# Two batches in one DRAM line and one double slot, in a cross-attention kernel

## Chip, cores and metric

The kernel runs on one core of one Trainium2 chip. The metric is the device time of one execution in microseconds (us), the median of several runs: 353.54 us over 3 runs (353.45 to 353.94) for the kernel before.

## The reference

For each of 64 batches b, `x[b]` has 512 rows of 512 numbers and `ctx[b]` 77 rows (keys) of 512 numbers, all float32:

```
scores  = x[b] @ ctx[b].T            # 512 x 77
weights = softmax(scores, axis=-1)
out[b]  = x[b] + weights @ ctx[b]    # 512 x 512
```

## The kernel before

Host code turns each batch round: one DRAM line a partition holds the 2048 numbers of x (4 tiles of 128 rows, each in 4 chunks of the 512 columns) and behind them the 308 numbers of ctx (4 chunks of 77), then 12 of padding up to W = 2368 (LINE = 64): 9472 bytes for each of the 128 partitions, 1184 KB a batch. Outputs leave in the same turned form, 8192 bytes a partition, 1024 KB a batch.

There are 8 slots (UNROLL) in SBUF for the inputs (`xc_sb`) and 8 for the outputs (`out_sb`); batch b uses slot b mod 8. Five engines run written-out streams that meet at semaphores. Step t of TensorE (`pe`) turns the context of batch t-1 (L302), makes the scores of batch t (L292, 64 matmuls), turns the probabilities of batch t-1 (L312) and makes the product of batch t-2 (L325, 8 matmuls into four PSUM banks `context`). In the same step ScalarE (`act`) takes the exponentials of batch t (L385) and copies the high parts of what was turned (L348); VectorE (`dve`) takes the maxima of batch t (L445), subtracts for the low part of the context of batch t-1 (L425, `low_ctx`), adds x to chunks 0 and 1 of the product of batch t-2 (L420, `add`), inverts the sums of batch t (L453), adds chunks 2 and 3, and subtracts for the low part of the probabilities of batch t-1 (L425, `low_probs`). GpSimd (`pool`) normalises batch t (L240) and arranges the context of batch t+1 (L225, L226); for this it first waits until batch t+1 is loaded. TensorE's L312 of batch t waits for `low_probs` of batch t-1, since both use the bank `pT_ps`, and for GpSimd's L240 of batch t. The product of the next batch waits, chunk by chunk, for the adds.

Transfers go over three DMA rings. SP (ring q1) loads: batch 0 in five pieces, the next seven whole, then the load of batch b+8 after the last add of batch b (`reload`, L192 and L174), because the add is the last reader of the slot. ACT (ring q10) stores batch t-2 in step t (L374), behind its copies. GpSimd (ring q0) stores in place of ACT every batch with b mod 8 = BY_POOL = 3, in step b+3, as two DMAs: partitions 0 to 125 and the last two (for batch 3: 0 to 119 and 120 to 125, with the last two by ACT, `rest_stored`). HALVES = 2 cuts its rows of 8192 bytes into two of 4096. The stores of batches 62 and 63 go chunk by chunk from SP (L187). Before the first add of batch b, VectorE waits until the store of batch b-8 out of the same slot has landed (`stored`, L416). A DMA raises its semaphore by 16.

Of the kernel before, what the change touches and what calls it, by code (L numbers as in the profile page):

```python
# [35 lines left out]
F32 = mybir.dt.float32  # L36
# [5 lines left out]
P = 128  # L42
# [12 lines left out]
HALVES = 2  # L55


class Batch:


    def __init__(self, i, offset):
        assert offset >= 0
        self.index = i * UNROLL + offset
        self.slot = offset % UNROLL
        self.parity = offset % 2
        self.round = i + offset // UNROLL
        self.offset = offset


def cross_attention(nc, xcT, outT):  # L70
    B, _, W = xcT.shape
    K, T, C = KEYS, TILES, CHUNKS
    R = T * P
    Z = K - Q
    assert 2 * Q < K < 3 * Q and K + Z <= P and R == C * P
    assert UNROLL % 2 == 0 and C * R * 4 <= 4 * 2048
# [6 lines left out]
    with ExitStack() as stack:  # L83
# [33 lines left out]
        x_loaded = [semaphore(f"x_loaded{s}") for s in range(UNROLL)]  # L117
        first_ctx_loaded = semaphore("first_ctx_loaded")
        first_loaded = [None] + [semaphore(f"first_loaded{t}") for t in range(1, T)]
        stored = [semaphore(f"stored{s}") for s in range(UNROLL)]  # L120
# [23 lines left out]


        assert B % UNROLL == 0 and BY_POOL + 3 < PEEL and BY_POOL < UNROLL - 2
# [4 lines left out]

        def stores_of(slot, rounds):
            return rounds * 2 if slot == BY_POOL else rounds
# [16 lines left out]
        @block.sync  # L170
        def _(sp):
            def load(b):
                if b.offset > 0:
                    sp.dma_start(xc_sb[b.slot][:], xcT[b.index]).then_inc(x_loaded[b.slot], DMA)  # L174
                    return

                sp.dma_start(xc_sb[0][:, T * R:W], xcT[0, :, T * R:W]).then_inc(first_ctx_loaded, DMA)  # L177
                for t in range(T):
                    rows = slice(t * R, t * R + R)
                    sp.dma_start(xc_sb[0][:, rows], xcT[0, :, rows]).then_inc(first_loaded[t] if t else x_loaded[0], DMA)  # L180

# [12 lines left out]

            for t in range(UNROLL):
                load(Batch(0, t))

            rounds = B // UNROLL - 1
            with sp.Fori(0, rounds) as i:
                for u in range(UNROLL):  # L200
                    reload(i, UNROLL + u)
            for t in range(UNROLL + rounds * UNROLL, B):
                reload(0, t)

            for t in range(B - 2, B):
                store_by_chunk(Batch(0, t))

            for s in range(UNROLL):
                by_chunk = s in ((B - 2) % UNROLL, (B - 1) % UNROLL)
                stores = stores_of(s, len(range(s, B, UNROLL))) + (C - 1 if by_chunk else 0)  # L210
                sp.wait_ge(stored[s], stores * DMA)
            sp.wait_ge(rest_stored, DMA)

        @block.gpsimd
        def _(pool):
# [54 lines left out]
        def _(pe):  # L270
# [9 lines left out]
            def score(b):  # L280
                if b.offset == 0:
                    pe.wait_ge(first_ctx_loaded, DMA)
                pe.wait_ge(x_loaded[b.slot], b.round * DMA + DMA)
# [3 lines left out]
                for t in range(T):  # L287
                    if b.offset == 0 and t > 0:
                        pe.wait_ge(first_loaded[t], DMA)
# [55 lines left out]
        def _(act):  # L345
# [43 lines left out]
            def step(i, t):  # L389
# [6 lines left out]
                if t >= 2 and (t == BY_POOL + 2 or t % UNROLL != BY_POOL + 2):  # L396
                    store(Batch(i, t - 2))
# [6 lines left out]
        def _(dve):  # L404
# [105 lines left out]
```

## Time and profile before

| | |
|---|---|
| median of 3 runs | 353.54 us |
| profiled execution, own time | 353.65 us |
| its span (first to last instruction) | 352.0 us |
| granted TensorE clock | 0.998 of full |
| DMA mean over the span | 412 GB/s |
| bytes read and written in DRAM | 77.59 MB and 67.11 MB |

The span is what the trace covers; the 1.65 us between it and the execution's own time lie around it. The page names busy time of each engine (a share of the span), a strip of 40 slices of 8.8 us each, the DMA rings with their packets, and groups of instructions. A packet is what one ring hands to one of the 16 DMA engines at a time: here one row of a transfer, or one completion of 4 bytes, of which each DMA has about 16.

### The profile page before, as it was taken

Reading aid. Unit: us, or ns where it says so; the run is one execution under the profiler, and the core shown is the slowest. Engines: PE = TensorE matmul, PEld = TensorE weight load, DVE = VectorE, ACT = ScalarE, POOL = GpSimd, SP = SyncE. Lnnn points to the kernel's source line nnn. Section 1 sums busy time; section 2 is a strip of 40 time slices with the busy share of each in tenths; the row PEclk is TensorE's granted clock in tenths of the full one; section 3 lists DMA queues with packets and bytes.
Section 4 is the critical chain, followed back from the end, with each engine's and each line's share of the span. In section 5 each row is a group of like instructions: output and inputs, shape, how many; then the busy total and the mean of one; then the engine's idle time right before and its main releaser. Section 6 shows DMA issues by size and latency. Waiting matters only on the chain.

```text
span 352.0 us, 13833 instructions
## 1 busy us (share of the span) xinstructions
PE 338.5 (96%) x5132; PEld 293.8 (83%) x5132; DVE 277.5 (79%) x519; ACT 267.7 (76%) x833; POOL 127.4 (36%) x278
## 2 busy tenths in 40 slices
PE   8799999999999999999999999999998999999983
PEld 6688888888888888888888888888887888888862
DVE  1288788787888888878878878888887888878785
ACT  1687887787787787788778778778777778768780
POOL 1333443434442352343443254234433245233240
PEclk9999999999999999999999999999999999999999
DMA  7999999999999999999999999999999999999878
GB/s 234 427 415 423 426 423 410 423 419 425 422 423 429 427 425 427 426 425 428 427 424 426 428 426 425 426 427 426 421 426 426 429 426 420 427 424 415 363 283 319
DMA packets 21524, 144.93 MB, mean 412 GB/s; under 512 B 2822, under 2 KB 2950, under 8 KB 6530
## 3 DMA queue, kind: packets, MB, share of 16 engines
q1 hardware_dynamic: 10944, 79.70, 54.3%
q10 hardware_dynamic: 7780, 56.64, 38.3%
q0 software_dynamic: 2784, 8.38, 6.1%
q8 instruction: 10, 0.16, 0.2%
q14 instruction: 6, 0.05, 0.0%
HBM read 77.59 MB, written 67.11 MB: 411 GB/s over the span
## 4 chain that ended last, share of the span: by engine, by line
PE 75%; DMA 17%; DVE 3%; ACT 2%; issue 1%; SPq 1%; DVEq 0%; ACTq 0%
PE scores L292 34%; PE context L325 26%; DMA xc_sb<-xcT 17%; PE pT_ps L312 9%; PE ctx_ps L302 6%; DVE out_sb L420 2%; ACT pT L348 1%; ACT exps L385 1%; SPq L180 0%; DVE pT L425 0%; DVE ctx L425 0%; DVEq L83 0%; ACTq L83 0%; SPq L177 0%; DVE inv_sum L453 0%
## 5 line engine op out<-in xcount | busy, mean ns | idle before, releaser
L420 DVE TENSOR_TENSOR out_sb<-context,xc_sb 128x512 f32<-128x512 f32 x256 | 164.3, 684 | 0.9
L348 ACT ACTIVATE pT<-pT_ps 96x512 fp32r<-96x512 f32 (+2 forms) x192 | 113.3, 590 | 65.9 <-PE pT_ps L312 63.7
L292 PE MATMUL scores<-xc_sb 128*64 128x77 f32 x4096 | 152.3, 231 | 3.3 <-DMA xc_sb<-xcT 3.2
L292 PEld LDWEIGHTS scores<-xc_sb 128*64 128x64 f32 x4096 | 142.3, 136 | 15.0 <-issue 9.0
L240 POOL TENSOR_TENSOR probs<-exps,inv_sum 128x308 f32<-128x308 f32 (+1 forms) x128 | 73.4, 595 | 211.0 <-DVE inv_sum L453 164.1
L325 PE MATMUL context<-pT,ctx 128*128 128x512 f32 x512 | 134.5, 404 | 0.8 <-issue 0.8
L325 PEld LDWEIGHTS context<-pT,ctx 128*128 128x128 f32 x512 | 91.4, 189 | 18.0 <-issue 1.2
L385 ACT ACTIVATE exps<-scores,neg_max 128x77 f32<-128x77 f32 x256 | 78.1, 317 | 7.2 <-DVE neg_max L445 7.2
L445 DVE TENSOR_REDUCE neg_max<-scores 128x4 f32<-128x308 f32 x64 | 30.6, 478 | 60.4 <-PE scores L292 60.4
L348 ACT ACTIVATE ctx<-ctx_ps 128x512 fp32r<-128x512 f32 (+1 forms) x128 | 75.6, 591 | 2.3
L385 ACT ACTIVATION_READ_ACCUMULATOR exps<-scores,neg_max 128x1 f32 x256 | 51.3, 201 | 0.0
L425 DVE TENSOR_TENSOR pT<-pT_ps,pT 77x512 fp32r<-77x512 f32 x64 | 43.4, 678 | 1.1 <-ACT pT L348 1.0
L425 DVE TENSOR_TENSOR ctx<-ctx_ps,ctx 77x512 fp32r<-77x512 f32 x64 | 43.3, 677 | 0.7 <-ACT ctx L348 0.6
L312 PE MATMUL pT_ps<-identity,probs 128*128 128x128 f32 x256 | 41.9, 286 | 2.0 <-DVE pT L425 2.0
L302 PEld LDWEIGHTS ctx_ps<-identity,ctx_cols 128*128 128x128 f32 x256 | 31.8, 140 | 9.4 <-issue 0.9
L302 PE MATMUL ctx_ps<-identity,ctx_cols 128*128 128x128 f32 x256 | 38.7, 273 | 0.7 <-DVE ctx L425 0.7
L312 PEld LDWEIGHTS pT_ps<-identity,probs 128*128 128x128 f32 x256 | 26.7, 140 | 7.7 <-POOL probs L240 1.9
L225 POOL COPY ctx_cols<-xc_sb 128x308 f32<-128x308 f32 x64 | 28.4, 443 | 1.7 <-DMA xc_sb<-xcT 1.7
L226 POOL COPY ctx_cols<-xc_sb 128x180 f32<-128x180 f32 x64 | 21.5, 336 | 0.0
L453 DVE RECIPROCAL inv_sum<-row_sum 128x4 f32<-128x4 f32 x64 | 11.4, 178 | 6.3 <-ACT exps L385 2.7
L248 POOL DMA_DIRECT2D outT<-out_sb x16 | 11.2, 702 | 0.0
L274 PE MATMUL context<-ones 128*128 128x512 f32 x12 | 4.9, 585 | 1.6 <-DVE ones L406 1.6
(12 smaller groups left out, 7.5 us busy)
## 6 DMA issues: line engine op xcount, KB each, us to landing
xc_sb<-xcT SPq DMA_DIRECT2D x63, 1184.0 KB, 19.9
outT<-out_sb ACTq DMA_DIRECT2D x54, 1024.0 KB, 12.3
outT<-out_sb POOLq DMA_DIRECT2D x7, 1008.0 KB, 18.5
outT<-out_sb SPq DMA_DIRECT2D x8, 256.0 KB, 2.9
xc_sb<-xcT SPq DMA_DIRECT2D x4, 256.0 KB, 4.2
outT<-out_sb POOLq DMA_DIRECT2D x1, 960.0 KB, 17.7
xc_sb<-xcT SPq DMA_DIRECT2D x1, 160.0 KB, 2.3
outT<-out_sb POOLq DMA_DIRECT2D x7, 16.0 KB, 19.9
```

What stands on the lines that cost most here:

```text
L225: nc.gpsimd.tensor_copy(cols[:, :, 0:K], source[:])
L226: nc.gpsimd.tensor_copy(cols[:, :, K:K + Z], source[:, :, Q:K]).then_inc(ctx_cols_ready, 1)
L240: last = nc.gpsimd.tensor_tensor(probs[b.parity][:, :, cols], source, scale.to_broadcast(list(source.shape)), ALU.mult)
L292: last = nc.tensor.matmul(tiles(scores[b.parity])[h, t, :], x_sb[b.slot][:, t, c, h], ctxT_sb[b.slot][:, c, :], start=(c == 0), stop=(c == ...
L302: last = nc.tensor.transpose(ctx_ps[:, c * P:(c + 1) * P], ctx_cols[b.parity][:, c, :], identity[:])
L312: last = nc.tensor.transpose(pT_ps[:, t * P:(t + 1) * P], probs[b.parity][:, t, :], identity[:])
L325: last = nc.tensor.matmul(context[c][:], ctx[b.parity][n][:, c * P:(c + 1) * P], pT[b.parity][n][:], start=(n == 0), stop=(n == 1))
L348: return nc.scalar.activation(out, in_, ACT.Copy)
L385: last = nc.scalar.activation(exps[s][:, r, :], tiles(scores[s])[:, r, :], ACT.Exp, bias=neg_max[s][:, r:r + 1], accum_out=row_sum[s][:, r ...
L420: nc.vector.tensor_tensor(out, context[c][:].rearrange("p (t r) -> p t r", t=T), x_sb[b.slot][:, :, c, :], ALU.add).then_inc(chunk_added, 1)
L425: return nc.vector.tensor_tensor(out, value, high.bitcast(F32), ALU.subtract)
L445: nc.vector.tensor_reduce(neg_max[b.parity][:], tiles(scores[b.parity]), AX.X, ALU.max, negate=True).then_inc(neg_max_ready, 1)
```

## The change

Pairs of batches (0 and 1, 2 and 3, ...) share a DRAM line and a double slot: the line holds x of both, then ctx of both, `N = 2048` and `USED = 2 * (2048 + 308) = 4712` numbers, in a line of W = 4736. There are 4 double slots for the inputs (`pair_sb`) and 4 for the outputs (`sums_sb`); a batch's slot is a half of one. A load takes the 18848 used bytes of each line and leaves the padding. The first six batches come one at a time, the context of batches 2 and 3 (and of 4 and 5) ahead of them in one piece. A reload waits for the adds of both batches. ACT stores in every second step, both batches of a pair at once (16384 bytes a partition), but of the pair that holds slot 3 only the even batch; GpSimd stores the odd one as before, still in step b+3 and in rows of 4096 bytes. Semaphores go by pair, and so do VectorE's waits: the even batch waits for all stores out of its double slot, those of GpSimd among them.

```diff
-        xc_sb = [sbuf(f"xc_sb{s}", [P, W]) for s in range(UNROLL)]
-        x_sb = [slot[:, 0:T * R].rearrange("p (t c r) -> p t c r", t=T, c=C) for slot in xc_sb]
-        ctxT_sb = [slot[:, T * R:T * R + C * K].rearrange("p (c k) -> p c k", c=C) for slot in xc_sb]
-
-        out_sb = [sbuf(f"out_sb{s}", [P, C * R]) for s in range(UNROLL)]
+        pair_sb = [sbuf(f"pair_sb{s}", [P, W]) for s in range(UNROLL // 2)]
+        X = [slice(n * N, n * N + N) for n in range(2)]
+        CTX = [slice(2 * N + n * C * K, 2 * N + n * C * K + C * K) for n in range(2)]
+        x_sb = [pair_sb[s // 2][:, X[s % 2]].rearrange("p (t c r) -> p t c r", t=T, c=C) for s in range(UNROLL)]
+        ctxT_sb = [pair_sb[s // 2][:, CTX[s % 2]].rearrange("p (c k) -> p c k", c=C) for s in range(UNROLL)]
+
+        sums_sb = [sbuf(f"sums_sb{s}", [P, 2 * N]) for s in range(UNROLL // 2)]
+        out_sb = [sums_sb[s // 2][:, X[s % 2]] for s in range(UNROLL)]
...
+        def wait_for_load(engine, b):
+            if 0 < b.offset < SINGLES:
+
+                engine.wait_ge(single_loaded[b.offset], DMA if b.offset > 2 and b.offset % 2 else 2 * DMA)
+            elif b.offset >= SINGLES:
+
+                rounds = b.round if b.slot < SINGLES else b.round + 1
+                engine.wait_ge(pair_loaded[b.slot // 2], rounds * DMA)
...
-            def load(b):
-                if b.offset > 0:
-                    sp.dma_start(xc_sb[b.slot][:], xcT[b.index]).then_inc(x_loaded[b.slot], DMA)
-                    return
-
-                sp.dma_start(xc_sb[0][:, T * R:W], xcT[0, :, T * R:W]).then_inc(first_ctx_loaded, DMA)
+            def load_singles():
+                sp.dma_start(pair_sb[0][:, CTX[0]], xcT[0, :, CTX[0]]).then_inc(first_ctx_loaded, DMA)
                 for t in range(T):
                     rows = slice(t * R, t * R + R)
-                    sp.dma_start(xc_sb[0][:, rows], xcT[0, :, rows]).then_inc(first_loaded[t] if t else x_loaded[0], DMA)
-
-            def store_by_chunk(b):
-
-                for c in range(C):
-                    sp.wait_ge(chunk_added, b.index * C + c + 1)
-                    part = slice(c * R, c * R + R)
-                    sp.dma_start(outT[b.index, :, part], out_sb[b.slot][:, part]).then_inc(stored[b.slot], DMA)
+                    sp.dma_start(pair_sb[0][:, rows], xcT[0, :, rows]).then_inc(first_loaded[t], DMA)
+                sp.dma_start(pair_sb[0][:, CTX[1]], xcT[0, :, CTX[1]]).then_inc(single_loaded[1], DMA)
+                sp.dma_start(pair_sb[0][:, X[1]], xcT[0, :, X[1]]).then_inc(single_loaded[1], DMA)
+                both = slice(2 * N, USED)
+                for n in range(2, SINGLES, 2):
+                    tile, row = pair_sb[n // 2], xcT[n // 2]
+                    sp.dma_start(tile[:, both], row[:, both]).then_inc(single_loaded[n], DMA)
+                    sp.dma_start(tile[:, X[0]], row[:, X[0]]).then_inc(single_loaded[n], DMA)
+                    sp.dma_start(tile[:, X[1]], row[:, X[1]]).then_inc(single_loaded[n + 1], DMA)
+
+            def load(b):
+                slot = b.slot // 2
+                sp.dma_start(pair_sb[slot][:, 0:USED], xcT[b.pair, :, 0:USED]).then_inc(pair_loaded[slot], DMA)
 
             def reload(i, t):
                 b = Batch(i, t)
 
-                sp.wait_ge(chunk_added, (b.index - UNROLL) * C + C)
+                sp.wait_ge(chunk_added, (b.index + 1 - UNROLL) * C + C)
                 load(b)
 
-            for t in range(UNROLL):
+            load_singles()
+            for t in range(SINGLES, UNROLL, 2):
                 load(Batch(0, t))
...
-                for u in range(UNROLL):
+                for u in range(0, UNROLL, 2):
                     reload(i, UNROLL + u)
-            for t in range(UNROLL + rounds * UNROLL, B):
+            for t in range(UNROLL + rounds * UNROLL, B, 2):
...
+                b = Batch(0, t)
+                for c in range(C):
+                    part = slice(t % 2 * N + c * R, t % 2 * N + c * R + R)
+                    sp.wait_ge(chunk_added, b.index * C + c + 1)
+                    sp.dma_start(outT[b.pair, :, part], sums_sb[b.slot // 2][:, part]).then_inc(
+                        pair_stored[b.slot // 2], DMA)
...
-                    nc.gpsimd.dma_start(outT[b.index, lines], out_sb[b.slot][lines],
-                                        max_dma_last_dim=C * R * 4 // HALVES).then_inc(stored[b.slot], DMA)
+                    nc.gpsimd.dma_start(outT[b.pair, lines, X[1]], sums_sb[b.slot // 2][lines, X[1]],
+                                        max_dma_last_dim=N * 4 // HALVES).then_inc(pool_stored, DMA)
 
             def step(i, t):
 
                 b = Batch(i, t + 1)
-                pool.wait_ge(x_loaded[b.slot], b.round * DMA + DMA)
+                wait_for_load(pool, b)
...
-                lines = slice(MANY if b.offset == BY_POOL else 0, P)
-                act.dma_start(outT[b.index, lines], out_sb[b.slot][lines]).then_inc(
-                    rest_stored if b.offset == BY_POOL else stored[b.slot], DMA)
+                cols = X[0] if b.slot == BY_POOL else slice(0, 2 * N)
+                act.dma_start(outT[b.pair, :, cols], sums_sb[b.slot // 2][:, cols]).then_inc(
+                    pair_stored[b.slot // 2], DMA)
+                if b.offset == BY_POOL:
+                    rest = slice(MANY, P)
+                    act.dma_start(outT[b.pair, rest, X[1]], sums_sb[b.slot // 2][rest, X[1]]).then_inc(rest_stored, DMA)
...
-                if t >= 2 and (t == BY_POOL + 2 or t % UNROLL != BY_POOL + 2):
+                if t >= 3 and t % 2:
                     store(Batch(i, t - 2))
...
-                if b.offset >= UNROLL and c == 0:
-
-                    dve.wait_ge(stored[b.slot], stores_of(b.slot, b.round) * DMA)
-                    if b.offset == BY_POOL + UNROLL:
+                if b.offset >= UNROLL and c == 0 and b.slot % 2 == 0:
+
+                    dve.wait_ge(pair_stored[b.slot // 2], b.round * DMA)
+                    if b.slot // 2 == BY_POOL // 2:
+                        dve.wait_ge(pool_stored, b.round * 2 * DMA)
+                    if b.offset == BY_POOL - 1 + UNROLL:
                         dve.wait_ge(rest_stored, DMA)
...
```

The host code and the DRAM tensors follow: `xcT` is (32, 128, 4736), `outT` (32, 128, 4096).

## Rows read from the trace of the kernel before

**Rows 1.** Page: PE's busy time, 40 slices, rings (share of engines), first load.

```profile
PE 338.5 (96%) x5132; PEld 293.8 (83%) x5132; DVE 277.5 (79%) x519; ACT 267.7 (76%) x833; POOL 127.4 (36%) x278
...
GB/s 234 427 415 423 426 423 410 423 419 425 422 423 429 427 425 427 426 425 428 427 424 426 428 426 425 426 427 426 421 426 426 429 426 420 427 424 415 363 283 319
...
q1 hardware_dynamic: 10944, 79.70, 54.3%
q10 hardware_dynamic: 7780, 56.64, 38.3%
q0 software_dynamic: 2784, 8.38, 6.1%
...
xc_sb<-xcT SPq DMA_DIRECT2D x1, 160.0 KB, 2.3
```

**Rows 2.** Waits: who waited for whom, us in total, times, longest.

```profile
DVE neg_max L445 <- PE scores L292: 60.4, 63, 5.8
...
PEld scores L292 <- DMA xc_sb<-xcT: 6.0, 12, 1.9
PE scores L292 <- DMA xc_sb<-xcT: 3.2, 3, 1.6
```

**Rows 3.** TensorE's timeline (start us, us, what), batches 3 and 28.

```profile
20.77 2.38 PE L292 MATMUL scores<-xc_sb 128*64 128x77 f32 x64
...
150.60 2.38 PE L292 MATMUL scores<-xc_sb 128*64 128x77 f32 x64
```

**Rows 4.** TensorE's timeline, scores of batches 51, 59 and 63.

```profile
271.04 1.17 PE L292 MATMUL scores<-xc_sb 128*64 128x77 f32 x28 [0.92 <-DMA xc_sb<-xcT]
...
313.48 0.70 PE L292 MATMUL scores<-xc_sb 128*64 128x77 f32 x14 [0.63 <-DMA xc_sb<-xcT]
...
334.62 2.38 PE L292 MATMUL scores<-xc_sb 128*64 128x77 f32 x64
```

**Rows 5.** Loads of L174, issued at 60:240 us, then at 241:292 us.

```profile
DMA to landing us min/median/max: 15.8/19.9/23.9
...
DMA to landing us min/median/max: 23.1/25.6/25.9
```

**Rows 6.** Rings in 130.3:143.9, 143.9:147, 274:290, 339.2:342.5 and 127.3:129.2 us.

```profile
q1 hardware_dynamic: 302, 2.55, 44.3%
q10 hardware_dynamic: 300, 2.20, 38.3%
q0 software_dynamic: 297, 1.05, 18.9%
...
q0 software_dynamic: 55, 0.00, 1.0%
...
q1 hardware_dynamic: 435, 3.67, 54.2%
q10 hardware_dynamic: 434, 3.16, 46.9%
...
q0 software_dynamic: 315, 1.02, 89.5%
...
q10 hardware_dynamic: 10, 0.00, 0.3%
```

**Rows 7.** Timelines of GpSimd, SP and VectorE around a store of GpSimd.

```profile
126.30 1.39 POOL L248 DMA_DIRECT2D outT<-out_sb  x2
...
120.66 5.52 SPq L174 DMA_DIRECT2D xc_sb<-xcT  x2
...
154.07 1.29 DVE L420 TENSOR_TENSOR out_sb<-context,xc_sb 128x512 f32<-128x512 f32 x2
```

**Rows 8.** Rings in 126.3:130.3 us, between that issue and its data.

```profile
q1 hardware_dynamic: 157, 1.33, 78.2%
q10 hardware_dynamic: 63, 0.39, 23.5%
```

**Rows 9.** The line of GpSimd's stores, L248.

```profile
DMA to landing us min/median/max: 6.4/18.7/20.4
```

**Rows 10.** Timelines of VectorE (subtraction) and TensorE (transposes of probabilities).

```profile
151.55 0.68 DVE L425 TENSOR_TENSOR pT<-pT_ps,pT 77x512 fp32r<-77x512 f32 x1
...
152.91 0.65 PE L312 MATMUL pT_ps<-identity,probs 128*128 128x128 f32 x4
```

More of the change, by code:

```diff
@@ L55 @@
 HALVES = 2
+SINGLES = 6
 class Batch:
@@ L67, in __init__ @@
         self.offset = offset
+        self.pair = i * (UNROLL // 2) + offset // 2
 def cross_attention(nc, xcT, outT):
-    B, _, W = xcT.shape
+    B, W = 2 * xcT.shape[0], xcT.shape[2]
     K, T, C = KEYS, TILES, CHUNKS
     R = T * P
+    N = T * R
+    USED = 2 * (N + C * K)
     Z = K - Q
     assert 2 * Q < K < 3 * Q and K + Z <= P and R == C * P
-    assert UNROLL % 2 == 0 and C * R * 4 <= 4 * 2048
+    assert UNROLL == 8 and USED <= W and C * R * 4 <= 4 * 2048
     PEEL = (B - 1) % UNROLL
@@ L115, in cross_attention @@
         context = [psum(f"context{c}", [P, R]) for c in range(C)]
-        x_loaded = [semaphore(f"x_loaded{s}") for s in range(UNROLL)]
+        pair_loaded = [semaphore(f"pair_loaded{s}") for s in range(UNROLL // 2)]
         first_ctx_loaded = semaphore("first_ctx_loaded")
-        first_loaded = [None] + [semaphore(f"first_loaded{t}") for t in range(1, T)]
-        stored = [semaphore(f"stored{s}") for s in range(UNROLL)]
+        first_loaded = [semaphore(f"first_loaded{t}") for t in range(T)]
+        single_loaded = [None] + [semaphore(f"single_loaded{b}") for b in range(1, SINGLES)]
+        pair_stored = [semaphore(f"pair_stored{s}") for s in range(UNROLL // 2)]
+        pool_stored = semaphore("pool_stored")
         rest_stored = semaphore("rest_stored")
@@ L150, in lists @@
             return [slice(n, m) for n, m in zip(cuts, cuts[1:])]
-        def stores_of(slot, rounds):
-            return rounds * 2 if slot == BY_POOL else rounds
         def tiles(bank):
@@ L199, in _ @@
             with sp.Fori(0, rounds) as i:
-                for u in range(UNROLL):
+                for u in range(0, UNROLL, 2):
                     reload(i, UNROLL + u)
-            for t in range(UNROLL + rounds * UNROLL, B):
+            for t in range(UNROLL + rounds * UNROLL, B, 2):
                 reload(0, t)
             for t in range(B - 2, B):
[L206 to L211, printed above, removed]
+                b = Batch(0, t)
[4 more added lines that the diff above has]
+                        pair_stored[b.slot // 2], DMA)
+            sp.wait_ge(pool_stored, len(range(BY_POOL, B, UNROLL)) * 2 * DMA)
             sp.wait_ge(rest_stored, DMA)
+            for s in range(UNROLL // 2):
+                last = s == (B - 1) % UNROLL // 2
+                sp.wait_ge(pair_stored[s], (len(range(2 * s, B, UNROLL)) + (2 * C - 1 if last else 0)) * DMA)
         @block.gpsimd
@@ L282, in score @@
                     pe.wait_ge(first_ctx_loaded, DMA)
-                pe.wait_ge(x_loaded[b.slot], b.round * DMA + DMA)
+                wait_for_load(pe, b)
                 if b.offset >= 2:
@@ L287, in score @@
                 for t in range(T):
-                    if b.offset == 0 and t > 0:
+                    if b.offset == 0:
                         pe.wait_ge(first_loaded[t], DMA)
@@ L495 @@
     ctxT = np.asarray(ctx_1024).reshape(B, K, C, P).transpose(0, 3, 2, 1).reshape(B, P, C * K)
-    assert K == KEYS and T == TILES and C == CHUNKS
-    W = -(-(R * C + C * K) // LINE) * LINE
-    xcT = np.zeros((B, P, W), np.float32)
-    xcT[:, :, 0:R * C] = xT
-    xcT[:, :, R * C:R * C + C * K] = ctxT
+    assert K == KEYS and T == TILES and C == CHUNKS and B % 2 == 0
+    N = R * C
+    W = -(-2 * (N + C * K) // LINE) * LINE
+    xcT = np.zeros((B // 2, P, W), np.float32)
+    xcT[:, :, 0:2 * N] = xT.reshape(B // 2, 2, P, N).transpose(0, 2, 1, 3).reshape(B // 2, P, 2 * N)
+    xcT[:, :, 2 * N:2 * N + 2 * C * K] = ctxT.reshape(B // 2, 2, P, C * K).transpose(0, 2, 1, 3).reshape(
+        B // 2, P, 2 * C * K)
     nc = bacc.Bacc("TRN2", target_bir_lowering=False, num_devices=1)
     xcT_dram = nc.dram_tensor("xcT", xcT.shape, F32, kind="ExternalInput").ap()
-    outT_dram = nc.dram_tensor("outT", (B, P, C * R), F32, kind="ExternalOutput").ap()
+    outT_dram = nc.dram_tensor("outT", (B // 2, P, 2 * N), F32, kind="ExternalOutput").ap()
     cross_attention(nc, xcT_dram, outT_dram)
@@ L508 @@
     outT = result.results[0]["outT"]
-    return np.ascontiguousarray(outT.reshape(B, P, C, T, P).transpose(0, 3, 4, 2, 1)).reshape(B, R, D)
+    return np.ascontiguousarray(outT.reshape(B // 2, P, 2, C, T, P).transpose(0, 2, 4, 5, 3, 1)).reshape(B, R, D)
```

2 lines of the change are left out of this document (1 added, 1 removed).

## The prediction

> **What bounds the kernel now.** I read the page first, then the waits, then TensorE's timeline, then the DMA rings stretch by stretch. The page [rows 1] shows PE busy 96% of the span, and beside it the three DMA rings (q1 the loads of SP, q10 the stores of ACT, q0 those of GpSimd), which take 54.3 + 38.3 + 6.1 = 98.7% of the 16 engines' time. Both are full. The waits [rows 2] say who gives way: TensorE waited 6.0 + 3.2 us for loads, and VectorE waits for TensorE's scores 63 times, 60.4 us in all, 0.96 us a batch.
>
> The timeline [rows 3] gives the pace: scores of batch 3 start at 20.77, of batch 28 at 150.60, so a batch takes 129.83 / 25 = 5.193 us without a stall (8 batches: 41.5 us). Batch 63 would start at 20.77 + 60 x 5.193 = 332.3; it starts at 334.62 [rows 4]. The 2.3 us are load lateness, 0.92 us at 271.04, 0.63 us at 313.48, the rest in crumbs: between 60 and 240 us a load lands 15.8 to 23.9 us after its issue, between 241 and 292 us 23.1 to 25.9 [rows 5]. DMA falls behind slowly, eight slots hide it until batch 51.
>
> How far behind: q10 took 0.383 x 16 x 352 = 2157 us for 7780 packets and 56.64 MB, q0 344 us for 2784 and 8.38 MB. Two equations give 15 ns a packet and 36.0 us a MB; q1's 10944 packets and 79.70 MB then come to 3033 us against 3058 read. The work of the engines is 0.987 x 352 = 347.5 us each, 43.4 us per 8 batches against TensorE's 41.5.
>
> **The change: bytes and packets.** A row of a load was one packet of 9472 B, of a store 8192 B. Now 29 loads have rows of 18848 B and 23 ACT stores rows of 16384 B; 8 ACT stores keep 8192 B. Packets (rows plus 16 completions a DMA): loads 29 x 144 for pairs and 13 x 144 for the singles of the first six batches, 6048, where there were 68 x 144 = 9792; ACT 31 x 144 + 3 = 4467 for 7780. That is 7057 fewer, x 15 ns / 16 = 6.6 us less for each DMA engine, and 0.39 MB of padding x 36.0 / 16 = 0.9 us. DMA work falls to 340 us, 42.5 per 8 batches: still 1.0 above TensorE's 41.5. If nothing else moved, at most the 2.3 us of stalls could come back, since under them lies TensorE's floor.
>
> **Who takes turns.** This is the step that decides. In 130.3 to 143.9 us all three rings have work, and they move 302, 300 and 297 packets; in 274 to 290 the two that have work move 435 and 434 [rows 6]. Each engine takes one packet from each ring that has one, whatever its size: 16 x 13.6 / 300 = 0.73 us a turn over all packets, and for a turn with three whole rows 0.356 + 0.310 + 0.163 = 0.83 us by the prices above (9472, 8192 and 4096 B). GpSimd's store is cut at 4096 B (HALVES), 16 turns an engine: 130.3 + 16 x 0.83 = 143.6, and its data end by 143.9. The change doubles the rows of the other two rings and leaves this one: a row costs 0.015 + 0.0188 x 36 = 0.694 and 0.605 us, a turn 0.694 + 0.605 + 0.163 = 1.46 us. Sixteen turns take 23.4 us where they took 13.3.
>
> The Trainium skill says otherwise: "DMA: Bandwidth & Descriptors", section "Queues, rings and completion order", has an engine drain a whole packet of some 9 to 17 descriptors from one ring before it switches. By that, GpSimd's 16 rows would go in about one turn, 4 us of lead + 9 x 1.30 + 2.6 = 18 us, and the sum would stay at TensorE's floor. The nearly equal counts of packets of unequal size do not settle how many go at a time, but the stretch's end does fit one at a time.
>
> **The wait that becomes early.** Take batch 19, whose store GpSimd issues at 126.30 [rows 7]. No q0 packet starts before 130.3, where only q1 and q10 move anything [rows 8] (4.0 us of lead), data end by 143.9, and completions of both its DMAs (55 packets, 0.00 MB) run to 147 [rows 6]: 20.7 us after the issue; over all windows the longer of the two takes up to 20.4 us from its own, 0.8 us later, issue [rows 9]. Until now the add of batch 27 asked for this, 33 us after the issue. Now the double slot is asked for by the even batch: the add of batch 26, at 154.07 [rows 7] (in the step whose scores, of batch 28, start at 150.60 [rows 3]), 27.8 us after the issue. Behind the waiting add on VectorE stand the other adds, the reciprocal (GpSimd's normalising waits for it) and the low part of the probabilities, for which TensorE's transposes wait; that subtraction ended at 151.55 + 0.68 = 152.23 in the step before, and the transpose began at 152.91 [rows 10]. So 0.7 us of lateness is hidden, the rest stops TensorE.
>
> In full contention the landing is 4.0 + 23.4 + 5.0 = 32.4 us (the 5.0: 3.1 us of completions are about 3 turns and half a us; turns grow from 0.68 to 1.31). That is 4.6 us late, 3.9 us of stall. With none: the first turns go while the other rings are idle. There a GpSimd turn costs 0.21 us (1.02 MB in 3.3 us is 15.6 rows an engine, 339.2 to 342.5 [rows 6]), and the whole takes under 7 us.
>
> **When the others are idle.** After the change SP and ACT issue together, every second batch, 10.4 us apart. The half store and pair load come after the adds of batch 19, at 120.66 [rows 7], the next at 131.0. From issue to data I take 0.9 us on an idle ring, an estimate from the first load, whose 160 KB landed in 2.3 us [rows 1]. Eight turns of 0.694 + 0.310 = 1.0 us then end at 129.6 if the rings had no backlog; the next data start at 132. Between 130.3 and 132 GpSimd is alone: 1.7 / 0.21 = 8 turns. Eight turns of 1.46 follow, and it lands at 143.7 + 5 = 148.7, 5 us before it is asked for. (Such a gap is in the trace: q10 moves only completions in 127.3 to 129.2 [rows 6].) Each us of backlog X removes about 4 of those cheap turns, 5 us of landing; from X = 1.7 on it is late, and at X = 2.3 fully contended.
>
> Backlog from window to window: the next three pairs of transfers cost 24 turns of 1.30 = 31.2, plus 0.16 for each GpSimd turn outside the gap. From 132 this ends at 163.2 + 1.3 to 2.6 with unevenness of 0.3, against 163.1 for an empty start: X grows from 0 to about 1.7 to 2, then 2.5. At the first window (batch 3) it is near 0: the first eight batches, 9.65 MB at the 0.427 MB a us of the page's second slice [rows 1], have landed by about 29 us with the slow first slice counted, hardly touched by stores. So the second or third window stalls; a stall of 2 to 4 us gives DMA that time and empties the backlog, and it begins anew. Of seven windows (asked for by batches 10, 18, ..., 58) I take three, with 3 us each: 9 us. Bounds: none (0) and all seven at 3.9 (27).
>
> **Other edits.** The start: batch 1 now comes as 1232 + 8192 B rows in place of 9472, 15 ns x 8 more; batch 2 waits for both contexts, 0.2 MB / 0.42 = 0.4 us later, while it starts a step of 5.2 us before the 20.77 of batch 3 [rows 3] and a load takes 1.21 / 0.427 = 2.8 us after the one before: 0, at worst 0.4. Pair loads: issued at 120.66 for batches 26 and 27, asked for by 26, two steps of 5.19 before batch 28 at 150.60, so 19.6 us later; with no backlog they take 0.9 + 8 x 1.30 = 11.3. Margin 8.3 us, less 2.6 for GpSimd's turns: hidden while X stays under 5.7. The stores of pairs are asked for 33 us after issue and land in 12 to 19: hidden. Fewer DMA issues on SP and ACT: neither's sequencer is waited for, 0. The end: batch 60's store goes with batch 61's, 5.2 us later, 8 rows an engine of 0.605 = 4.9 us alone, while rates fall to 363, 283 and 319 GB/s in the last slices [rows 1]; it fits, +0.2 (0 to 1.5).
>
> **Sum.** The profiled execution took 353.65 (span 352.0 + 1.65). 353.65 - 2.3 + 9.0 + 0.2 = 360.5; the median of the runs is 0.1 lower: 360.4 us.
>
> **Rivals.**
> 1. The other side: GpSimd's store lands within 28.5 us everywhere, because an engine's turns go by bytes or by several rows, or because the gap stays. Then TensorE's floor shows: 353.54 - 2.3 + 0.2 = 351.5. For it speaks 0.9 + 6.6 us of DMA work saved; against it the equal packet counts. It decides at the landing: 28.5 us.
> 2. That store is in time, but loads are late as before: 1.0 us of backlog a period over seven is 7 to 9 us, past the 5.7 us of margin by 2 or 3. That takes the place of the 2.3: 353.9.
> 3. GpSimd's store never finds a gap (its lead grows with the longer rows in flight, or transfers after a gap start sooner): seven stalls of 3.9: 353.54 - 2.3 + 27.3 + 0.2 = 378.7.
> That the rows are cut in hardware to their old size, so that nothing changes but the waits, leaves 20.7 us of landing and belongs to rival 2.
>
> **Chances.** The forecast 0.50 (own range 355 to 368), rival 1 0.25, rival 2 0.15 (two thirds of it within 0.2%), rival 3 0.10. A change under 0.2%, 0.7 us, can't be told from none here. Faster 0.25; same 0.10; slower 0.50 + 0.05 + 0.10 = 0.65. The range 351.3 to 372 leaves out rival 3 and little else.
>
> **What would show it.** In the profile after: packets of 18848 and 16384 B (q1 near 7200 packets, q10 near 4470); GpSimd's stores landing in some 24 us in some windows and about 30 in others; idle time of DVE before an add, put down to a DMA of outT, 3 us each, with TensorE waiting for VectorE's subtraction in the same step; loads landing well before they are asked for after each such stall. I am wrong if those stores land under 28 us throughout, or if TensorE waits for loads instead. If the packet counts of three rings in a contended stretch are far from equal, the step on turns is what failed.

## The result, and the profile after it

The changed kernel takes 366.25 us (median of 4 runs, 365.11 to 369.19), against 353.53 for the kernel before on the same chip: 1.035 times as long, 95% interval 1.031 to 1.040. The forecast was 360.4 with a range of 351.3 to 372. The sign and the mechanism held; of 12.7 us of loss 6.9 were foreseen. The profiled execution of after is the slowest of its four, 369.19 us (span 367.5), so its terms add up to about 3 us more than the median's. Three executions far above the rest (423, 477 and 556 us, at a granted clock of 0.56 to 0.76) are left out of the ranges below; none of them moves a median by more than 0.03 us.

Page of the kernel after: busy time, PE's granted clock in 40 slices, GB/s, rings, as in [rows 1].

```profile
PE 339.3 (92%) x5132; PEld 295.0 (80%) x5132; DVE 276.7 (75%) x519; ACT 267.8 (73%) x833; POOL 127.4 (35%) x278
...
PEclk9999999999999999999999999999999969999997
...
GB/s 255 420 401 392 414 368 420 430 426 417 425 435 429 401 386 408 427 429 406 406 427 418 426 377 405 401 430 413 381 410 412 429 323 370 399 412 422 214 257 315
...
q1 hardware_dynamic: 7200, 79.30, 53.3%
q10 hardware_dynamic: 4468, 56.64, 36.6%
q0 software_dynamic: 2784, 8.38, 6.3%
```

PE does the same work (339.3 us, 338.5 before) in a longer span. The strip of GB/s was near 425 in [rows 1]; now, from the fourteenth slice on, it dips to 401 and 386, 377, 381, and 323 and 370, one to two slices behind each of the late adds shown below, and the deepest dip ahead of the end is the slice where PEclk falls to 6. There DMA ran short of work, since a stalled step issues its transfers late. The packet counts are those of the prediction (7200; 4467 and one more).

Waits of after, as in [rows 2] (PEld is TensorE's loading of weights):

```profile
DVE sums_sb L447 <- DMA outT<-sums_sb: 15.5, 4, 5.0
PEld pT_ps L334 <- POOL probs L262: 14.8, 5, 4.3
PE pT_ps L334 <- DVE pT L452: 14.4, 6, 4.2
...
PEld scores L314 <- DMA pair_sb<-xcT: 5.3, 5, 1.9
PE scores L314 <- DMA pair_sb<-xcT: 4.1, 5, 1.7
```

The first line did not exist before: VectorE's add (L447) waits four times, 15.5 us, for a store. The next two are the chain behind it: GpSimd's normalising and VectorE's subtraction are late, and TensorE's transposes wait for them. Line of GpSimd's stores (L270), as in [rows 9]:

```profile
who waited for it (us, times):
  DVE sums_sb L447: 15.5, 4
...
DMA to landing us min/median/max: 4.6/9.0/31.9
```

Before, these were 6.4/18.7/20.4. Now they lie apart: in two windows under 11 us, in one at 24, in four over 30. VectorE's and TensorE's timeline at the four late adds (those of batches 18, 34, 42 and 50):

```profile
115.73 1.29 DVE L447 TENSOR_TENSOR sums_sb<-context,pair_sb 128x512 f32<-128x512 f32 x2 [3.88 <-DMA outT<-sums_sb]
...
119.01 0.63 PE L334 MATMUL pT_ps<-identity,probs 128*128 128x128 f32 x4 [3.09 <-DVE pT L452]
...
203.57 1.29 DVE L447 TENSOR_TENSOR sums_sb<-context,pair_sb 128x512 f32<-128x512 f32 x2 [3.08 <-DMA outT<-sums_sb]
...
247.83 1.29 DVE L447 TENSOR_TENSOR sums_sb<-context,pair_sb 128x512 f32<-128x512 f32 x2 [3.54 <-DMA outT<-sums_sb]
...
293.55 1.29 DVE L447 TENSOR_TENSOR sums_sb<-context,pair_sb 128x512 f32<-128x512 f32 x2 [5.00 <-DMA outT<-sums_sb]
...
296.84 1.09 PE L334 MATMUL pT_ps<-identity,probs 128*128 128x128 f32 x4 [4.21 <-DVE pT L452]
297.58 3.76 PE L347 MATMUL context<-pT,ctx 128*128 128x512 f32 x8
```

Each time TensorE stands 0.8 us less than VectorE (3.88 and 3.09, 5.00 and 4.21; 2.30 and 2.76 at the two between): the slack that the prediction took as 0.7. Each add starts 0.02 to 0.03 us after the second DMA of GpSimd's pair landed (115.70, 203.54, 247.81, 293.53), 31.3 to 32.7 us after the first was issued.

The last stall cost more than its wait. In the windows of 283 to 294.7, 294.7 to 301.5 and 301.5 to 313 us (us, PE, PEld, DVE, ACT, POOL busy, PEclk, DMA share, GB/s):

```profile
283.00:294.70 11.70, 9.63 (x156) 8.31 (x154) 5.85 (x11) 8.22 (x26) 1.81 (x4) 1.00 1.01 431
294.70:301.50 6.80, 4.66 (x14) 3.81 (x15) 5.26 (x12) 2.98 (x11) 2.78 (x6) 0.50 0.88 377
301.50:313.00 11.50, 11.50 (x186) 10.06 (x186) 8.86 (x17) 8.26 (x26) 4.83 (x11) 1.00 0.86 323
```

During the 4.2 us in which TensorE had nothing to do its granted clock fell to 0.50, the 1.2 GHz level, and stayed there until 301.5. The 8 context matmuls at 297.58 took 3.76 us, where at full clock they take 2.10. After the three shorter stalls it stayed at 1.00.

**Where the time went**, by TensorE's scores as in [rows 3, 4], of batches 3 and 63:

```profile
20.30 2.38 PE L314 MATMUL scores<-pair_sb 128*64 128x77 f32 x64
...
348.48 2.38 PE L314 MATMUL scores<-pair_sb 128*64 128x77 f32 x64
```

Batch 63 began at 334.62 before and at 348.48 after. Batch 3 began 0.47 us earlier (20.30) and a step without a stall takes 5.18 us on the mean, so with no lateness at all it would have begun at 331.1. The 17.4 us above that are: the four steps with a late add, 8.30, 7.53, 8.00 and 11.62 us instead of 5.18, together 14.7 (the 6.4 of the last are 4.2 of wait and 2.2 of half clock); late loads, 2.6; and 0.1 of rounding. From batch 63's scores to the end it took 19.0 us instead of 17.3. Sum: 353.65 - 3.5 + 17.4 + 1.7 = 369.2, the profiled time.

One load was late, too, which the forecast had called hidden (TensorE's timeline, batch 28; its load was issued at 133.44 and landed at 154.41):

```profile
154.46 2.38 PE L314 MATMUL scores<-pair_sb 128*64 128x77 f32 x64 [1.46 <-DMA pair_sb<-xcT]
```

**Why a store in the gap is late all the same.** Rings around the store issued at 216.56: first 221.2 to 224.6 us, then 225 to 242.

```profile
q0 software_dynamic: 305, 0.92, 68.7%
q1 hardware_dynamic: 33, 0.34, 25.9%
q10 hardware_dynamic: 29, 0.13, 10.1%
...
q1 hardware_dynamic: 215, 3.73, 54.4%
q10 hardware_dynamic: 216, 3.24, 45.2%
q0 software_dynamic: 35, 0.09, 1.4%
```

Nearly the whole store, 0.92 of 1.03 MB, goes in 3.4 us, in the gap that the forecast described. But the last 0.09 MB, some 22 rows of 4096 B, take another 17 us. In the trace's record of each packet most of them start in two trains, at 225.27, 226.73, 228.19 and so on to 235.49, and at 227.28, 228.74, 230.20 and so on to 237.50, with the last row at 242.05. The steps are 1.46 us: one row for each row of 18848 B and each of 16384 B, 0.701 + 0.611 + 0.159 = 1.47 us a turn. So they belong in the main to two engines, which were still busy with the earlier pair when the others had their gap (read from these times, as the records don't name engines). The landing is that of the engine farthest behind.

It is so at the late adds of batches 34, 42 and 50, where 181, 219 and 223 of the store's 256 rows start within 3.5 us of the first. At that of batch 18 only 78 do: the other two rings had work on most engines from the start, and there was hardly a gap.

### The profile page after: what moved, and what is told of

Same layout as the page of the kernel before. It is cut to its first block, busy times and chain, and to the rows that moved or that the text cites. A ratio compares the mean times of both kernels' runs of the same rounds, so it can differ in the third digit from the quotient of the medians.

```text
span 367.5 us, 13622 instructions
## 1 busy us (share of the span) xinstructions
PE 339.3 (92%) x5132; PEld 295.0 (80%) x5132; DVE 276.7 (75%) x519; ACT 267.8 (73%) x833; POOL 127.4 (35%) x278
## 3 DMA queue, kind: packets, MB, share of 16 engines
q0 software_dynamic: 2784, 8.38, 6.3%
## 4 chain that ended last, share of the span: by engine, by line
PE 43%; DMA 43%; DVE 4%; issue 3%; ACT 3%; SPq 1%; POOL 1%; DVEq 0%; ACTq 0%; POOLq 0%
DMA outT<-sums_sb 25%; PE scores L314 19%; DMA pair_sb<-xcT 17%; PE context L347 15%; PE pT_ps L334 6%; PE ctx_ps L324 4%; DVE sums_sb L447 3%; ACT exps L410 2%; DVE pT L452 1%; ACT pT L370 1%; SPq L191 0%; POOL probs L262 0%; DVE inv_sum L480 0%; POOL ctx_cols L247 0%; DVEq L87 0%
## 5 line engine op out<-in xcount | busy, mean ns | idle before, releaser
L447 DVE TENSOR_TENSOR sums_sb<-context,pair_sb 128x512 f32<-128x512 f32 x256 | 164.3, 683 | 19.0 <-DMA outT<-sums_sb 15.5
L314 PE MATMUL scores<-pair_sb 128*64 128x77 f32 x4096 | 152.2, 231 | 4.1 <-DMA pair_sb<-xcT 4.1
L314 PEld LDWEIGHTS scores<-pair_sb 128*64 128x64 f32 x4096 | 142.2, 136 | 15.5 <-issue 10.2
L347 PEld LDWEIGHTS context<-pT,ctx 128*128 128x128 f32 x512 | 92.5, 191 | 17.9 <-issue 1.2
L324 PEld LDWEIGHTS ctx_ps<-identity,ctx_cols 128*128 128x128 f32 x256 | 31.9, 141 | 9.4 <-issue 1.1
L247 POOL COPY ctx_cols<-pair_sb 128x308 f32<-128x308 f32 x64 | 28.4, 444 | 1.6 <-DMA pair_sb<-xcT 1.6
L248 POOL COPY ctx_cols<-pair_sb 128x180 f32<-128x180 f32 x64 | 21.5, 336 | 0.0
L480 DVE RECIPROCAL inv_sum<-row_sum 128x4 f32<-128x4 f32 x64 | 11.3, 177 | 6.1 <-ACT exps L410 2.7
L270 POOL DMA_DIRECT2D outT<-sums_sb x16 | 11.2, 702 | 0.0
## 6 DMA issues: line engine op xcount, KB each, us to landing
pair_sb<-xcT SPq DMA_DIRECT2D x29, 2356.0 KB, 17.3
```

The source lines that it names most:

```text
L247: nc.gpsimd.tensor_copy(cols[:, :, 0:K], source[:])
L248: nc.gpsimd.tensor_copy(cols[:, :, K:K + Z], source[:, :, Q:K]).then_inc(ctx_cols_ready, 1)
L314: last = nc.tensor.matmul(tiles(scores[b.parity])[h, t, :], x_sb[b.slot][:, t, c, h], ctxT_sb[b.slot][:, c, :], start=(c == 0), stop=(c == ...
L324: last = nc.tensor.transpose(ctx_ps[:, c * P:(c + 1) * P], ctx_cols[b.parity][:, c, :], identity[:])
L347: last = nc.tensor.matmul(context[c][:], ctx[b.parity][n][:, c * P:(c + 1) * P], pT[b.parity][n][:], start=(n == 0), stop=(n == 1))
L447: nc.vector.tensor_tensor(out, context[c][:].rearrange("p (t r) -> p t r", t=T), x_sb[b.slot][:, :, c, :], ALU.add).then_inc(chunk_added, 1)
```

## The experiments

The ten kernels ran in three groups, each beside its own runs of before (medians 353.72, 353.86 and 353.99).

**1. The wait for GpSimd's store put back to the odd batch, all else as after.** In the add's code:

```
                 if b.offset >= UNROLL and c == 0 and b.slot % 2 == 0:
                     dve.wait_ge(pair_stored[b.slot // 2], b.round * DMA)
-                    if b.slot // 2 == BY_POOL // 2:
-                        dve.wait_ge(pool_stored, b.round * 2 * DMA)
-                    if b.offset == BY_POOL - 1 + UNROLL:
+                if b.offset >= UNROLL and c == 0 and b.slot == BY_POOL:
+                    dve.wait_ge(pool_stored, b.round * 2 * DMA)
+                    if b.offset == BY_POOL + UNROLL:
                         dve.wait_ge(rest_stored, DMA)
```

> Kernel after; only VectorE's wait for GpSimd's store goes back to the odd batch of the double slot, whose half that store reads (33 us after the issue in place of 27.8). If the early wait made the loss (my theory): the store still lands as late, up to about 32.7 us after the issue, but no add waits for it for long; the four stalls (12 to 15 us with the clock that they cost) go. What is left of loads that come late and of the end: 353 to 356 us. If the pairing of loads is the cause: still over 360, with TensorE waiting for loads.

Measured: 355.09 us (353.73 to 356.86), ratio 1.003 [1.000, 1.006]. GpSimd's line and TensorE's waits:

```profile
DMA to landing us min/median/max: 4.6/27.8/32.0
...
PEld scores L314 <- DMA pair_sb<-xcT: 4.9, 9, 1.7
PE scores L314 <- DMA pair_sb<-xcT: 2.7, 6, 1.4
```

The store lands as late as in after, and nobody waits for it; no add waits for a DMA. 11.2 of the 12.7 us are gone. It is a near thing: one of these stores landed at 158.57 us, and the add that asks for it started at 158.68. (The median of the landings is higher than in after. The stalls of after let the other rings run empty, which fits; it was not tested by itself.) What remains, 1.4 us, is about what late loads and the tail show; the tail still takes 19.0 us.

**2. The early wait kept, GpSimd's rows uncut** (`HALVES = 1` for 2).

> Kernel after; HALVES = 1, so GpSimd's store has 8 rows of 8192 B an engine in place of 16 of 4096 B; the early wait stays. If each engine takes one row from each ring in turn: 8 turns of 0.694 + 0.605 + 0.310 = 1.61 us are 12.9 us, landing at most 4 + 12.9 + 5 = 22 us after the issue, before the 27.8: no stall, 353 to 356 us. If the rings share by bytes, or the landing is a matter of the two engines or of the completions, it still lands at about 30 us and the time stays at 365.

Measured: 364.41 us (363.89 to 364.88), ratio 1.029 [1.021, 1.037]. Page, GpSimd's line, waits:

```profile
q0 software_dynamic: 1408, 8.37, 6.6%
...
DMA to landing us min/median/max: 5.8/15.4/18.7
...
PEld scores L314 <- DMA pair_sb<-xcT: 16.7, 19, 1.9
```

Half as many rows, and the longest landing falls from 31.9 to 18.7 us, with the same bytes. That is strong evidence for turns by packet, and no add waits. The time was missed: from batch 30 on every pair of loads is 0.6 us late, with one load landing every 11.03 us where two steps of TensorE take 10.36. By the packet records the uncut store puts 8 rows on nearly all of 16 engines, where the cut one puts 18 rows on each of 14. So an engine's turns fall from 18 to 8, and its bytes by a ninth, too little to explain the landing. Runs 8 and 9 take up the late loads.

**3. The early wait kept, loads and ACT's stores cut back to rows of about the old size.**

```
-... xcT[b.pair, :, 0:USED]).then_inc(...)
+... xcT[b.pair, :, 0:USED], max_dma_last_dim=USED * 4 // 2).then_inc(...)
-... outT[b.pair, :, cols], sums_sb[b.slot // 2][:, cols]).then_inc(...)
+... outT[b.pair, :, cols], sums_sb[b.slot // 2][:, cols], max_dma_last_dim=N * 4).then_inc(...)
```

> Kernel after, but pair loads are cut at 9424 B and ACT's stores at 8192 B: the pairing and the early wait stay, only the packets are as before (0.83 us a turn). If long rows made the landing late: GpSimd's stores land within 21 us, no stall of an add; DMA work is back near 346 us, so loads may come late: 353 to 357. If it is the pairing or the early wait by itself: 363 to 367.

Measured: 358.32 us (357.72 to 359.24), ratio 1.012 [1.004, 1.020]. Page, GpSimd's line, waits:

```profile
q1 hardware_dynamic: 10912, 79.30, 54.0%
...
DMA to landing us min/median/max: 4.7/17.0/19.3
...
PEld scores L315 <- DMA pair_sb<-xcT: 10.1, 19, 1.7
```

GpSimd's own rows are untouched, and its landing is back under 19.3 us (before: 20.4). The late adds are gone, the early wait notwithstanding. The gain stops at 358, with a load late 19 times. Rows as short as before and two batches asked for at the time of one are both at hand as causes; no run separates them.

**4. The kernel before, with the early wait alone.**

```
+                    if b.slot == BY_POOL - 1:
+                        dve.wait_ge(stored[BY_POOL], stores_of(BY_POOL, b.round) * DMA)
-                    if b.offset == BY_POOL + UNROLL:
+                    if b.offset == BY_POOL - 1 + UNROLL:
                         dve.wait_ge(rest_stored, DMA)
```

> Kernel before, with the early wait alone: the add of the even batch (slot 2) also waits for GpSimd's store out of slot 3, 27.8 us after its issue. It lands after 20.7 us there, so theory: no change, 353.5 (within 0.2%). If the order of waits by itself costs: slower by 5 us or more.

Measured: 353.66 us beside 353.72, ratio 0.9985 [0.996, 1.001]. GpSimd's stores land at most 20.1 us after their issue, no add waits for one, and that is in time for a question after 27.8. Runs 1, 3 and 4 together: the late adds need both the early wait and the long rows. Long rows alone leave 1.4 us of loss (run 1), the early wait alone none (run 4).

**5. The kernel before, GpSimd's rows cut in four** (`HALVES = 4`).

> Kernel before with HALVES = 4: the same bytes of GpSimd's store in rows of 2048 B, 32 an engine. If an engine takes one row from each ring in turn whatever its size: 32 turns of 0.356 + 0.310 + 0.090 = 0.76 us are 24 us, so both DMAs have landed 31 us after the first issue in place of 20.7, with the other rings just as busy. If rings share by bytes: 21 us as before. The time stays near 353.5 either way, since the add asks for it after 33 us.

Measured, one execution: 354.69 us beside 353.86. This does not decide the question, since the edit did not do what it was meant to: GpSimd's ring still shows 2784 packets, the data ones of 4096 B. Two pieces of 2048 B go out as one packet here. The landing stays (18.5 us at the middle), as it should if turns count packets, but no turn was added.

**6. Run 1, with the stores of batches 60 and 61 sent one by one by ACT.**

```
-            steps(act, step, end=B)
+            steps(act, step, end=B - 2, rounds=ROUNDS - 1)
+            for t in range(B - 2, B):
+                step(0, t, store_too=False)
+                store_half(Batch(0, t - 2))
```

`store_half` stores one batch, its half of the pair; the wait at the program's end counts one store more.

> The kernel with the wait at the odd batch, and the stores of batches 60 and 61 one by one from ACT (two of 1024 KB, the first a step earlier) in place of one of 2048 KB. From the start of the last scores to the end it took 19.0 us there and 17.3 in the kernel before. If the late double store holds up the last chunks: 17.3 to 17.8 us again, so the time falls by 1.3 to 1.7 from 355.1 to 353.4 to 353.8. If the end goes by something else (the adds, the ring of SP): stays 355.

Measured: 352.52 us (351.54 to 354.84, 12 runs), ratio to before 0.996 [0.994, 0.999]: the only kernel here whose interval lies below 1, by 0.4%. Page, its last line the stores of the last two batches (KB each, median us to landing):

```profile
GB/s 239 418 429 335 416 383 422 429 421 427 417 423 433 432 424 424 428 432 430 416 431 431 432 431 419 429 432 430 422 432 427 433 426 426 428 429 431 393 287 338
...
outT<-sums_sb SPq DMA_DIRECT2D x8, 256.0 KB, 2.7
```

The same line of after says 3.8, and its strip ends in 422 214 257 315. Here the late slices are 393, 287 and 338, and from batch 63's scores (333.86) to the end it takes 16.9 us for 19.0. In after one store of 2048 KB, issued at 354.71 and landed at 362.24, shared the engines with the last ones, issued from 357.26 on.

**7. Run 6 with loads batch by batch (rows of 9424 B), stores in pairs.** In the DRAM line each batch's ctx follows its x, and each reload waits for the adds of its own batch alone.

> As the one before, but loads go batch by batch again (rows of 9424 B, each reload after the adds of its own batch, six and not five steps ahead); stores stay in pairs of 16384 B rows. DMA work lies between (3.1 us under the kernel before by 3300 fewer packets, 0.9 by the padding). If the early asking for pair loads is what is left of the loss: no load is late, TensorE's floor, 351.5. If unequal rows starve the loads (9424 B against 16384 B in a turn): loads late, over 355.

Measured: 353.37 us (352.66 to 355.92), ratio 0.9985 [0.996, 1.001]. Neither expectation fits well: not the gain hoped for, and 0.85 us behind run 6. Its profiled execution is its slowest (355.92), with loads late at seven places, 7.9 us on PEld's row. The loads' landing rose (median 22.3 us) and the stores' fell (12.4 us for 2048 KB): with unequal rows each turn gives the longer row's ring more. This again fits turns by packet.

**8. Run 1 without GpSimd's stores, ACT storing every pair.** GpSimd's store and its waits are taken out, and `cols` is always both batches.

> The kernel with the wait at the odd batch, but ACT stores all pairs and GpSimd none (no third ring, all 31 store rows 16384 B). If only GpSimd's store and its wait made the loss: 352 to 355, loads late by at most 2 us. If the pairing of loads and stores is itself slow: over 358.

Measured: 363.16 us (363.06 to 364.55), ratio 1.027 [1.024, 1.031], where a gain was possible. Rings in 186 to 208 us and TensorE's last steps:

```profile
q1 hardware_dynamic: 310, 5.07, 54.1%
q10 hardware_dynamic: 309, 4.41, 47.0%
...
326.03 2.38 PE L310 MATMUL scores<-pair_sb 128*64 128x77 f32 x64 [0.59 <-DMA pair_sb<-xcT]
...
337.05 2.38 PE L310 MATMUL scores<-pair_sb 128*64 128x77 f32 x64 [0.59 <-DMA pair_sb<-xcT]
```

337.05 - 326.03 = 11.02 us for each pair, 0.59 of it waiting. In the packet records the first 15 of a load's 16 completions come at a pace of 10.45 us a pair, the last at one of 11.0, until every load waits for it. The distance between last and second-last grows (us, every second pair):

```
second-last 105.2 126.1 147.0 167.9 188.8 209.7
last        105.2 127.2 149.1 171.1 193.2 215.3
```

One of the 16 engines takes 5% longer for the same work, and a transfer that uses all 16 lands when it does.

**9. The kernel before without GpSimd's stores.**

> Kernel before, ACT stores all batches, GpSimd none. The packet records of the pair kernel with ACT alone show 15 DMA engines that need 10.45 us for a pair's load and store and one that needs 11.0, so every load waits for that one. If that engine is slow in any kernel and GpSimd's store (14 of 16 engines take its rows) only spares it: the same here, a load every 5.5 us once the slots are used up, 358 to 364 us. If the slow engine comes with the long rows: no change or a gain by fewer packets, 352 to 354.

Measured: 360.56 us (360.1 to 361.25), ratio 1.016 [1.009, 1.024]. Waits, then the ACT stores of 60 to 150, 150 to 240 and 240 to 300 us (count, KB each, us to landing), then TensorE's timeline:

```profile
PEld scores L289 <- DMA xc_sb<-xcT: 11.7, 21, 1.3
...
outT<-out_sb ACTq DMA_DIRECT2D x17, 1024.0 KB, 15.1
outT<-out_sb ACTq DMA_DIRECT2D x18, 1024.0 KB, 21.2
outT<-out_sb ACTq DMA_DIRECT2D x11, 1024.0 KB, 24.1
...
261.22 2.38 PE L289 MATMUL scores<-xc_sb 128*64 128x77 f32 x64 [0.31 <-DMA xc_sb<-xcT]
266.77 2.38 PE L289 MATMUL scores<-xc_sb 128*64 128x77 f32 x64 [0.31 <-DMA xc_sb<-xcT]
```

5.55 us a batch, with the short rows as well, where TensorE's step is 5.19. In the packet records one engine again lags: its last completion of a load comes at 338.4, and all engines but it are through at 327.7. So the slow engine is no product of the long rows, nor of GpSimd's ring, which is not in use here. In before and in run 6 GpSimd's cut store goes to 14 of 16 engines; that it leaves out the slow one fits runs 1, 2, 8 and 9, but the records don't name engines, and it is not shown.

**10. After, with the tail of run 6 and the early wait kept.**

> Kernel after with its early wait and long rows, only the stores of batches 60 and 61 one by one as in the version that was faster. If the parts of the loss add up: 366.2 less 1.5 to 2, 364 to 365, with the late adds at batches 18, 34, 42 and 50 as they were. If the stalls depend on the end of the program (they can't by theory): another number of them.

Measured: 364.24 us (360.4 to 366.61), ratio 1.020 [1.009, 1.031]. Waits, and TensorE at three late adds:

```profile
DVE sums_sb L458 <- DMA outT<-sums_sb: 11.0, 3, 3.8
...
119.37 1.09 PE L335 MATMUL pT_ps<-identity,probs 128*128 128x128 f32 x4 [3.07 <-DVE pT L463]
...
206.85 0.63 PE L335 MATMUL pT_ps<-identity,probs 128*128 128x128 f32 x4 [3.00 <-DVE pT L463]
207.23 3.08 PE L348 MATMUL context<-pT,ctx 128*128 128x512 f32 x8
...
293.96 1.09 PE L335 MATMUL pT_ps<-identity,probs 128*128 128x128 f32 x4 [2.62 <-DVE pT L463]
```

The tail gives its 2 us here too: from batch 63's scores to the end the trace shows 17.0 us for after's 19.0. (By the medians, 366.25 and 364.24, it can't be told, with four executions of each over 4 and 6 us.) The early wait costs 11 to 12 us with either tail. This execution has three late adds (batches 18, 34 and 50) where after's had four, though the two kernels do the same up to batch 60: which windows find a gap is not fixed. That this makes the scatter of both kernels is likely but not shown; executions of before reach up to 4 us above their median too (357.99 beside 353.99). The first and last of these stalls, 3.07 and 2.62 us, dropped the clock to 0.50 before work went on (the four transposes take 1.09 us instead of 0.63); at the middle one it fell just after, at 208, where the next 8 context matmuls take 3.08 us. The stalls of 3.09, 2.30 and 2.76 us in after left it at 1.00.

## Why the prediction was right, and where it was off

**What bounds it.** Right. Without stalls a step takes 5.18 to 5.19 us before and after, TensorE's floor, and the one faster version, run 6, gains 1.3 of at most 2.3 us.

**Turns by packet.** Right, and now from five sides: late rows 1.46 us apart, the sum of one row of each ring; 215 and 216 packets of unequal size in the same 17 us; landing 31.9 against 18.7 us when GpSimd's rows are halved in number (run 2), 19.3 when the others' rows are halved in size (run 3); shares that follow row size (run 7). The rule that spoke against it, the Trainium skill's "DMA: Bandwidth & Descriptors", section "Queues, rings and completion order" (a whole packet of some 9 to 17 descriptors from one ring ahead of a switch), would have landed the store in 18 us by the prediction's estimate. The measured 31.3 to 32.7 deny that each of these rows is one of many in such a packet. With the rule's core, that an engine changes rings after a packet, the trace agrees (215 and 216 packets of unequal size); but the packet here is a single row.

**Landing of 32.4 us when contended.** Right in the number (31.3 to 32.7), off in its parts, so in part by luck: the errors cancel. The 16 turns on 16 engines are 18 on 14. The Trainium skill's "DMA: Bandwidth & Descriptors", section "Why a DMA increments its semaphore by 16 and not by 1", has the number of engines follow what divides the partition count, and 14 divides 126. It then has the rule's exception, 16 engines for some direct copies; run 2's uncut store, on all 16, agrees with that. No engine met 18 turns in full contention either: at batch 42 some 12 of the 18 came after the gap. The landing came 5.6 us after the last row's end at three of the late adds (2.4 at batch 18), not 5.0. Behind the rows of GpSimd's two DMAs stand 96 packets of 4 bytes, not 32, and on the engine that was last they too take turns with the long rows: at 243.51, 244.82, 246.13 and 247.44.

**The gap.** The mechanism was right, its reach was not. "Between 130.3 and 132 GpSimd is alone" treated 16 engines as one. At three of the four late adds most engines have the gap and finish in 3.5 us, yet a landing needs all. That the engine which lags in runs 8 and 9 is among the last here is likely, but not shown. An average over the rings cannot show this; only the tail of the landing can.

**Count and size of the stalls.** This is the term that was mis-sized: three of 3 us, 9 in all; it was four with 3.1, 2.3, 2.8 and 6.4 us, 14.7 in all. The count varies (three in run 10). "A stall empties the backlog, and it begins anew" held once: after batch 18's stall the next window was in time, but those of batches 34, 42 and 50 stalled one after another. The size of a bare stall was right (2.3 to 4.2 us of TensorE's time); what was not in the sum at all is the clock: TensorE at 1.2 GHz after a stall, 2.2 us more at batch 50. Run 10 has that in all its steps of 9.85, 9.62 and 9.16 us, whose waits were 3.07, 3.00 and 2.62.

**Loads hidden.** Missed by 2.6 us. The load for batch 28 landed 21.0 us after its issue, and TensorE waited 1.46 us for it. The forecast had a landing of 11 to 14 us and 19.6 us of time for it. The margin was counted with one speed for all engines. This is rival 2's outcome, late loads, present beside the forecast's; in run 2 and run 8 it becomes the bound.

**The tail.** +1.7 where +0.2 (0 to 1.5) was put. The error is in "it fits": the pair store landed in 7.5 us, ran at the same time as the last 256 KB stores, and delayed them (3.8 us to landing for 2.9). Splitting it takes back 2.0 to 2.1 us of the tail in runs 10 and 6.

**The gain of 7.5 us of DMA work** that the packets and padding were to save. The 6.6 us for 7057 packets were too many: the records give 9 ns a packet, not 15, so 4.0 us. That changed no result, since at most 2.3 us could come back, as forecast. Of these, run 6 gets 1.3; PEld still waits 4.8 us for loads in it.

Rivals 1 and 3 fell: neither all stores nor none were in time (four of seven windows stall, three don't).

**The loss by experiment,** each kernel against the before of its own group (after +12.7 us, run 1 +1.4, run 6 -1.3): the early wait with long rows makes 11.3 us, the single tail store 2.7, of which the traces show 2.1; what is left is 1.3 under before. That these add up to 12.7 proves nothing, since they are differences along one row of kernels. Run 10 is a check: -1.3 + 11.3 = +10.0 us, for +10.2 measured (four executions over 6 us).

Open: which engine is slow, and why; whether GpSimd's 14 engines are always the same; what decides that a stall of 2.6 us drops the clock in one execution and one of 3.1 does not in another; and what keeps run 3 at 358.

## What to carry to other kernels

In these traces rings share an engine by the packet, so longer rows on one ring slow every other: before joining transfers, take the slowest ring's rows an engine times the new turn, and compare with the time at which its buffer is asked for. When buffers are joined, keep each sub-buffer's own wait where it was (a store that reads the second half has to land only before the second half is written anew; here that is worth 5 us of time), and send the last stores unjoined. A transfer over 16 engines is done when the one farthest behind is, so judge a margin by the longest landing and not by the mean rate.

## What the runs showed of the hardware

- One DMA engine of the 16 takes about 5% longer (11.0 against 10.45 us for the same pair, run 8), in traffic of SP's and ACT's rings alone. The Trainium skill's "DMA: Bandwidth & Descriptors", section "Latency and other measured facts", has engines 7 and 15 usually slower, with contention from GpSimd's descriptor ring as its best guess. These traces agree that one lags, and speak against that cause for it: in runs 8 and 9 GpSimd stores nothing.
- Packet times in the records: 18848 B 701 ns, 16384 B 611, 9472 B 356, 8192 B 309, 4096 B 159, a completion 9. That is about 9 ns a packet and 36.7 us a MB; the 15 ns of the prediction was too high.
- Two pieces of 2048 B on GpSimd's ring leave as one packet of 4096 B (run 5).
- A store of 126 partitions by GpSimd took 14 engines with rows of 4096 B, and 16 with rows of 8192 B (after and run 2).
- Packets of 4 bytes behind the data take turns with the other rings' rows like any packet, here 1.31 us each, and so put off the landing (after, 243.51 to 247.44 us).
- TensorE's granted clock fell to its 1.2 GHz level at four of seven stalls of 2.3 to 4.2 us, in the stall or just after it, and stayed there while work had resumed (6.8 us in all in after). A stall cost up to half as much again as its wait (6.4 us for 4.2; 4.7 for 3.1).
